# Half stores issued by ScalarE instead of SyncE in a spectral filter on one core

**Profiler page.** The page is one execution under the profiler, slowest core; times in us unless marked ns, Lnnn a source line. Parts: engine busy times, 40 slices in busy tenths (PEclk is TensorE's granted clock), DMA queues, the critical chain, the costliest instruction groups (busy, mean ns, idle before and its releaser), DMA issues.

```text
span 1596.0 us, 30530 instructions
## 1 busy us (share of the span) xinstructions
PE 1326.5 (83%) x13306; PEld 830.7 (52%) x13306; DVE 922.4 (58%) x1493; ACT 370.2 (23%) x897; POOL 0.2 (0%) x4
## 2 busy tenths in 40 slices
PE   5888978888788887978888888887878878798875
PEld 1554636546464563736546464564646546364452
DVE  7265464755656465564655656465564655656457
ACT  1321322213222222322213222222322213222210
POOL 0000000000000000000000000000000000000000
PEclk9999999999999999999999999999999999999997
DMA  9639899797997979899797997979889797997938
GB/s 345 261 119 391 335 364 393 283 390 304 388 392 287 392 278 407 343 348 392 285 390 311 390 389 283 394 289 408 342 340 391 286 391 312 385 389 281 395 121 349
DMA packets 144740, 539.93 MB, mean 338 GB/s; under 512 B 12768, under 2 KB 13408, under 8 KB 144608
## 3 DMA queue, kind: packets, MB, share of 16 engines
q1 hardware_dynamic: 144608, 537.98, 87.2%
HBM read 269.50 MB, written 268.44 MB: 337 GB/s over the span
## 4 chain that ended last, share of the span: by engine, by line
DMA 42%; PE 37%; DVE 13%; ACT 4%; SPq 2%; issue 2%; DVEq 0%
DMA out<-x_slots 33%; DMA x_slots<-in_x 9%; PE ps L418 7%; DVE x_slots L671 5%; PE ps L367 4%; PE ps L511 4%; PE ps L458 4%; PE ps L467 4%; PE ps L478 4%; PE ps L384 4%; PE ps L400 2%; ACT spectrum L611 2%; PE ps L378 2%; PE ps L501 2%; PE ps L492 1%
## 5 line engine op out<-in xcount | busy, mean ns | idle before, releaser
L671 DVE TENSOR_TENSOR x_slots<-ps,x_slots 128x1024 f32<-128x1024 f32 x512 | 603.1, 1220 | 394.6 <-PE ps L418 394.6
L367 PE MATMUL ps<-x_slots,w_in_sb 128*32 128x256 f32 x4096 | 286.9, 399 | 162.3 <-DMA x_slots<-in_x 128.6
L418 PE MATMUL ps<-room,w_out_sb 32*128 32x512 f32 x2048 | 302.9, 661 | 31.5 <-DVE x_slots L671 29.4
L384 PE MATMUL ps<-mats_sb 128*128 128x256 bf16 x2154 | 278.6, 275 | 0.0
L367 PEld LDWEIGHTS ps<-x_slots,w_in_sb 128*32 128x32 f32 x4096 | 113.1, 112 | 273.4 <-DMA x_slots<-in_x 158.3
L540 ACT COPY projected<-ps 128x256 f32<-128x256 f32 x256 | 95.2, 372 | 581.6 <-PE ps L367 581.6
L384 PEld LDWEIGHTS ps<-mats_sb 128*128 128x128 bf16 x2154 | 207.1, 98 | 39.8 <-issue 12.3
L378 PEld LDWEIGHTS ps<-mats_sb,projected 128*128 128x128 f32 x512 | 52.9, 144 | 194.2 <-ACT projected L540 171.5
L418 PEld LDWEIGHTS ps<-room,w_out_sb 32*128 32x128 f32 x2048 | 83.7, 187 | 133.6 <-issue 120.0
L400 PE MATMUL ps<-mats_sb,spectrum 128*128 128x128 f32 x1024 | 139.7, 282 | 14.0 <-ACT spectrum L611 14.0
L400 PEld LDWEIGHTS ps<-mats_sb,spectrum 128*128 128x128 f32 x1024 | 125.1, 194 | 46.5 <-issue 28.1
(11 more groups left out here) (58 smaller groups left out, 692.9 us busy)
## 6 DMA issues: line engine op xcount, KB each, us to landing
x_slots<-in_x SPq DMA_DIRECT2D x256, 1024.0 KB, 11.8
out<-x_slots SPq DMA_DIRECT2D x512, 512.0 KB, 11.0
mats_sb<-in_mats SPq DMA_DIRECT2D x1, 609.5 KB, 4.0
w_out_sb<-in_w_out_t SPq DMA_DIRECT2D x8, 16.0 KB, 5.3
x_slots<-in_bin_numbers SPq DMA_DIRECT2D x1, 90.0 KB, 3.5
theta_sb<-in_theta SPq DMA_DIRECT2D x1, 65.0 KB, 4.1
x_slots<-in_bins SPq DMA_DIRECT2D x1, 65.0 KB, 3.8
reach_sb<-in_reach SPq DMA_DIRECT2D x1, 65.0 KB, 3.6
```

The lines of the kernel that those rows point to most:

```text
L367: mm = nc.tensor.matmul(pj[BAND * j:BAND * j + BAND, :], w_in_sb[:, k, :], xs[:, b.slot(t), k, 2 * W * rows:2 * W * rows + 2 * W], start=( ...
L384: nc.tensor.matmul(ps[:, bank, 0:C], idle[:, 0:P], idle, start=True, stop=True, skip_group_check=True)
L418: mm = nc.tensor.matmul(expanded[n % 3][:, i, :], w_out_sb[rows, e, P * k:P * k + P], y_sb[block % 2][rows, :], start=True, stop=True, til ...
L671: nc.vector.tensor_tensor(rows, expanded[n % 3], rows, ALU.add).then_inc(added, 1)
```

**Starting point.**

- time, median of 3: 1597.37 us (1596.53 to 1603.1)
- profiled execution, time / span: 1597.73 us / 1596.0 us
- PE, DVE, ACT busy: 1326.5, 922.4, 370.2 us (83%, 58%, 23%)
- dynamic queue q1: 537.98 MB, its packets 87.2% of 16 engines' span
- HBM over the span: 337 GB/s
- chain that ended last: DMA 42%, PE 37%, DVE 13%, ACT 4%
- in that chain: landing of out<-x_slots 33%, of x_slots<-in_x 9%
- landing, median: load of 1024 KB 11.8 us, half store of 512 KB 11.0 us

**Computes.**

```python
x_proj = jnp.einsum('mc,bchw->bmhw', w_in, x)
fs = jnp.fft.fftshift(jnp.fft.fft2(x_proj, norm='ortho'), axes=(-2, -1))
...
energy = jax.vmap(lambda w: jax.ops.segment_sum(w, bin_idx, num_segments=N_BINS))(weighted)
...
topv, topi = jax.lax.top_k(vals, K_PEAKS)
...
fs_enh = fs * gain[:, None, :, :]
x_enh = jnp.fft.ifft2(jnp.fft.ifftshift(fs_enh, axes=(-2, -1)), norm='ortho').real
out = jnp.einsum('cm,bmhw->bchw', w_out, x_enh)
return x + out
```

**Modification.** ScalarE gets a store function of its own and issues half stores 0 to 19 in the steps of its stream: in step s, behind its copies for tile s - 1 and of the rows, the halves added in step s - 1. SyncE issues the 16 loads of an image without stores between them, and half stores 20 to 31 behind load 15. For the last image ScalarE issues 0 to 19 as well. The two engines have queues of their own.

```diff
-FIRST_STORES = 6
+NEEDED = max(ADDED[t, k] for t in range(TILES - SPARE) for k in range(NK))
...
-                issued = 0
                 for t in range(TILES):
-                    if b.number > 0 and t >= SPARE:
-                        due = min(FIRST_STORES + NK * (t - SPARE), NK * (TILES - SPARE))
-                        for n in range(issued, due):
-                            store(b.before(), n)
-                        issued = due
                     load(b, t)
...
                 if b.number > 0:
-                    for n in range(issued, PAIRS):
+                    for n in range(NEEDED, PAIRS):
                         store(b.before(), n)
 
             batches(step)
-            for n in range(PAIRS):
+            for n in range(NEEDED, PAIRS):
                 store(Batch(B - 1), n)
...
+            def store(b, n):
+                t, k = ORDER[n]
+                slot = b.slot(t)
+                act.wait_ge(added, b.at(PAIRS, n + 1))
+                act.dma_start(out_tiles[b.number, t][:, k], xs[:, slot, k]).then_inc(slot_free[slot], 16)
+
             def stream(old, new):
...
                     if old and s in ROWS_AT and ROWS_AT[s][1] == 1:
                         copy_rows(old, ROWS_AT[s][0])
+                    if old and s >= 1:
+                        for n in range(NK * (s - 1), min(NK * s, NEEDED)):
+                            store(old, n)
                     if new and ahead <= s < TILES:
                         copy_projected(new, s)
```

**Estimate beforehand.** The prediction took transfers as the bound: 48.0 us of bytes, 3.0 of later start and 2.6 of dip give 53.6 against 56.0 us an image, 36 us over 15, taken as about 22: 1575 us, range 1538 to 1615.

**Outcome.** Run time went up by 1.8%.

The changed kernel takes 1627.22 us (median of 4 runs, 1624.84 to 1631.08) beside 1598.51 us before (now the median of 4 runs too): ratio 1.0178, 95% interval 1.0147 to 1.0208. It is slower by 28.7 us, or 1.9 us for each of the 15 images whose stores run beside the next image's loads. The profiled execution has a span of 1628.4 us.

What follows compares the result with a forecast made beforehand.

Steps and rivals of the forecast that it cites:

- the forecast gain: Over the 15 images with stores beside loads: 2.4 us each, 36 us in all, taken as about 22 us.
- the first stores 3.0 us later: Start of each image's stores: ScalarE issues stores 0 and 1 only behind its second row copy, transfers starting 3.0 us later.
- two issues cost 1.46 us of the issuing engine: ScalarE's steps: two store issues take 1.46 us, beside copies of about 0.4 us in a step of 3.3 to 5 us.
- a shorter loop: Store, load, projection and add: with stores out of SyncE's ordered list, both are issued when ready and the loop shortens.
- 8 us an image that were not bytes: First half store to load 14's landing: 56.0 us, of which 19.9 MB at 415 GB/s fill 48.0 us.
- a dip in the rate: The queue running thin from 785 to 790, at 197 GB/s: a loss of 2.6 us, assumed to stay.
- that stretch of 56.0 us: From the first half store's issue at 777.06 to load 14's landing at 833.06, with 20 half stores and 9 loads.
- the bound: The tail behind the last load is TensorE's and may hide some of the 36 us; about 22 us were taken.
- The strongest way to the other side: Full queue hides the shorter loop, dips stay, only later start counts: 15 times 2 to 3 us, about 1635 us; slower 0.24.

**Why the change was slower, and where the forecast gain was.**

The main cause is the late start of the stores. Half stores 0 and 1 stand on ScalarE behind the second row copy and are issued 2.40 and 1.64 us later in each image, while the transfer engines are idle. After that, but for a dip that both kernels have, the transfers run full in either kernel, 414 GB/s in the long middle window against 407, so most of the 0.65 MB that are missing 20 us into the stage (4.78 against 5.43 MB, 1.6 us at that rate) is still missing at 54 us (0.47 MB). Load 12 lands 3.0 us later; from there TensorE's own steps set the pace, and the last projection of the stage comes 1.83 us later. Fifteen images make 27 us of the 28.7 us measured. Three runs show it from both sides. With only the first two stores moved ahead of the row copy, the changed kernel takes 1608.08 us; with the stores put first in each ScalarE step, 1599.95 us (ratio to before 1.0027); with the first two stores held by 2.54 and 1.80 us in the kernel before, that one takes 1637.7 us (1.026).

Point by point:

- The prediction said that ScalarE would reach the first stores 3.0 us later, since the row copy that stands ahead ended at 780.03. This was right in kind, and somewhat large: it is 2.40 us for store 0, because ScalarE's sequencer issues as soon as the copy is started (both at 791.42 in the timeline after), not when it has ended.
- It said that two issues cost 1.46 us of the issuing engine, and that ScalarE has room for that. The room is there: in the first 18 us of the stage TensorE, VectorE and ScalarE work the same time in both kernels. But the 1.46 us were misread. That row merges two issues, of 0.55 and 0.33 us, and a wait for the second store's add between them; the median issue of a half store is 0.49 us on SyncE before and 0.46 us on ScalarE after. What ScalarE does pay is that wait: the copy of tile 2's projection, which stands behind the first four stores, comes 8.40 us into the stage instead of 7.93. It delays no projection (tile 3 begins at 10.3 us in both).

```profile
781.92 0.37 ACT L540 COPY projected<-ps 128x256 f32<-128x256 f32 x1 [1.89 <-PE ps L367]
794.37 0.37 ACT L534 COPY projected<-ps 128x256 f32<-128x256 f32 x1 [2.37 <-DVE x_slots L674]
```

- It said that loads and stores, freed from one ordered list, would close a shorter loop. Of 8 us an image that were not bytes the sum kept 2.6 for a dip in the rate and gave back the other 5.4, which against 3.0 us of later start left 2.4 us gained, 53.6 us against 56.0, and so 1575 us. This is the step that failed, in its size and in who hides it. The 8 us were too many: in that stretch of 56.0 us the kernel before moved 20.75 MB and not 19.9, since load 15 and later stores begin in it, so about 6 us were not bytes. And TensorE hides what the transfers give back: a step from tile 12 on takes 4.2 to 4.4 us of its own work, about 2 us of it products on a constant matrix, while the loads of the kernel before came one in 5.0 us. From tile 12 to tile 15 that kernel took 13.95 us (823.57 to 837.52), the changed one 13.01 without a wait, so 0.9 us an image were to be had there. In the changed kernel load 14 landed 0.7 us sooner than before and tile 15 was still projected 1.83 us later. With the stores first in each step loads 13 to 15 landed 1.1 to 3.0 us sooner than before the change, and tile 15 was projected at 64.66 us, before the change at 64.56. Only without those products in steps 12 to 15 does the order of the transfers show: with the stores first the kernel then took 1557.79 us, the kernel before with the same cut 1588.36. That is 30.6 us, or 2.0 us an image with no late start, where the sum had 5.4. In the changed kernel some 10 us of this can have reached the time, which is what it gains on the kernel before with its first stores held about as late (1637.7 us). The prediction named the bound ("TensorE's and may hide some of it") and allowed 14 of 36 us for it.
- A second thing stood against the gain. The transfer engines share their time between the two queues when both have work. From 804 to 838 us half of the changed kernel's bytes are the store queue's (below); this alone the program's balance of two half stores to a load would give in any order. But it holds in short stretches too: in the microsecond from 811 us the store queue moved 0.43 MB and the load queue 0.01, and in the one from 814, when the next load had begun to move, 0.20 and 0.23.

```profile
DMA packets 3782, 14.19 MB, mean 417 GB/s; under 512 B 329, under 2 KB 329, under 8 KB 3778
## 3 DMA queue, kind: packets, MB, share of 16 engines
q10 hardware_dynamic: 1980, 7.22, 52.0%
q1 hardware_dynamic: 1798, 6.91, 50.1%
```

  So a load no longer lands ahead of stores that used to be issued behind it. With the stores first in each step, loads 8 and 12 landed 2.0 and 1.2 us later than before the change, though 0.42 MB more had moved by 20 us. The Trainium skill, DMA: Bandwidth & Descriptors, section "Queues, rings and completion order", says that each transfer engine takes turns between the queues it has work for; the 0.20 and 0.23 MB agree with it. The same page, section "Issuing engines are not separate DMA queues", says that issuing from several engines saves only issue time; the trace agrees as to the rate, 417 GB/s from two queues here and 415 from one before.
- The strongest way to the other side, a full queue that hides the shorter loop so that only the later start counts, was priced at 1635 us; 1627.22 were measured, and slower had been given 0.24. It came close in mechanism too: the start counts and the dip stays (277 beside 254 GB/s). But the full queue hides the loop only up to tile 12, and behind that TensorE does.

Left open is the dip some 12 to 18 us into the stage, where the engines show a share of 0.88 to 0.97 at 254 to 277 GB/s. It is there in both kernels, so it is no part of the difference. With the stores first in each step it comes earlier, about 9 to 13 us into the stage, and takes less: that kernel moved 339 and 378 GB/s in the second and third window, the kernel before 387 and 254. That the 18 later stores are worth about 8 us follows from two medians (1608.08 and 1599.95); by which of their waits was not tried.

**What to carry to other kernels.**

A transfer put on a compute engine is issued at that engine's place in its own order. Where a stage begins with idle transfer engines and runs full afterwards, the first transfers set its end, so they go ahead of anything that the engine waits for. And before a gain in transfers is counted, set the step of the engine that uses the data beside the spacing of the loads: the gain is capped at the difference, here some 0.6 us in each step behind tile 12 (5.0 against 4.4 us), until that engine's step is cut too.

**What was not expected of the hardware.**

A second queue, for the same bytes, moved some loads sooner and others later. With the stores on time (first in each ScalarE step) loads 6 and 7 landed 3.1 and 2.2 us sooner than in the kernel before, loads 8 and 12 2.0 and 1.2 us later, and loads 13 to 15 1.1 to 3.0 us sooner again. With the change as made load 12 landed 3.0 us later, and 1.6 us of that came back when the first two stores were moved ahead of the row copy.

And taking the products on a constant matrix out of steps 12 to 15, in the kernel with early stores, cost next to no time in the stage that follows: from the last projection to the next image's first row copy the median is 31.6 us with them and without, and the sum over 15 images 476.1 and 479.1 us, though the mean granted clock of the profiled execution was 0.966 with them and 0.952 without. In the kernel before the same cut took that clock from 0.980 to 0.941, and there the loads kept most of the gain from showing (9 us in place of 42).
